# Attention A: probabilities evicted straight from PSUM, one numerator bank, projections and rope in halves

**Trace summary.** One profiled execution on the slowest core, in us unless ns is written; L12 is line 12 of the kernel. 1 busy time (PEld: TensorE's weight loads), 2 busy tenths in 40 slices (PEclk: granted clock), 3 DMA queues, 4 the chain that ended last, 5 costly groups with the idle time before them and its releaser, 6 DMA issues.

```text
span 1199.8 us, 15946 instructions; the slowest of 8 cores (1188.4 to 1199.8 us)
## 1 busy us (share of the span) xinstructions
PE 1086.2 (91%) x5560; PEld 825.2 (69%) x5560; DVE 871.5 (73%) x1554; ACT 609.1 (51%) x1193; POOL 328.4 (27%) x167
## 2 busy tenths in 40 slices
PE   2989999999989989999989998787998999999958
PEld 2856766766766766766766775555886788887747
DVE  7746996997997897887898889985367324745852
ACT  4415665675676676666667578774112101215710
POOL 2112530540440450350351321464023000012510
PEclk9989989989999999998999999888998999998979
DMA  6043042042042142142132034333520202214200
GB/s 212 18 97 86 1 121 73 10 121 70 13 115 59 29 116 52 36 111 56 37 94 71 21 67 109 89 125 95 188 71 1 70 1 95 81 53 104 68 0 36
DMA packets 32334, 86.09 MB, mean 72 GB/s; under 512 B 10462, under 2 KB 11518, under 8 KB 32254
## 3 DMA queue, kind: packets, MB, share of 16 engines
q1 hardware_dynamic: 31966, 84.03, 25.5%
q0 software_dynamic: 288, 1.05, 0.2%
HBM read 47.09 MB, written 10.44 MB: 48 GB/s over the span
## 4 chain that ended last, share of the span: by engine, by line
PE 68%; DVE 20%; POOL 4%; issue 3%; ACT 3%; DMA 2%; SPq 1%; ACTq 0%; DVEq 0%; POOLq 0%
PE banks L1046 18%; PE banks L1775 13%; PE banks L705 7%; DVE prob_lo L686 6%; DVE m_part L605 5%; PE banks L576 4%; PE banks L642 3%; PE banks L444 2%; PE banks L787 2%; PE banks L2009 2%; PE banks L1765 2%; PE banks L2114 2%; PE banks L1199 2%; DVE y L730 1%; PE banks L2083 1%
## 5 line engine op out<-in xcount | busy, mean ns | idle before, releaser
L686 DVE TENSOR_TENSOR prob_lo<-prob,prob_hi 128x512 fp32r<-128x512 f32 x357 | 307.7, 862 | 4.4 <-ACT prob_hi L665 3.7
L665 ACT CAST prob_hi<-prob 128x512 fp32r<-128x512 f32 (+3 forms) x384 | 197.0, 513 | 199.2 <-PE banks L705 194.5
L605 DVE TENSOR_REDUCE m_part<-banks 128x1 f32<-128x512 f32 (+3 forms) x384 | 209.5, 548 | 87.4 <-PE banks L579 60.2
L655 ACT ACTIVATE prob<-banks 128x512 f32<-128x512 f32 (+3 forms) x384 | 187.2, 487 | 21.9 <-DVE prob_lo L686 19.3
L576 PE MATMUL banks<-kst,qst 96*128 96x512 f32 (+3 forms) x384 | 158.2, 415 | 20.7 <-DVE m_part L605 17.1
L705 PE MATMUL banks<-prob_hi,vst 128*96 128x512 f32 (+3 forms) x384 | 146.1, 380 | 23.3 <-DVE prob_lo L686 9.7
L642 PE MATMUL banks<-qst,kst 98*128 98x512 f32 (+3 forms) x384 | 138.3, 360 | 3.3 <-ACT prob L655 3.1
L705 PE MATMUL banks<-prob_lo,vst 128*96 128x512 f32 (+3 forms) x384 | 136.3, 355 | 0.0
L1046 PE MATMUL banks<-xt_hi,wq_hi 128*128 128x512 f32 x336 | 115.2, 418 | 1.7 <-DVE vst L853 1.7
L1046 PE MATMUL banks<-xt_lo,wq_hi 128*128 128x512 f32 x336 | 111.6, 407 | 0.0
L1046 PE MATMUL banks<-xt_hi,wq_lo 128*128 128x512 f32 x336 | 111.0, 406 | 0.0
(11 more groups left out here) (277 smaller groups left out, 2083.9 us busy)
## 6 DMA issues: line engine op xcount, KB each, us to landing
wq_raw<-w_qkv_dram SPq DMA_DIRECT2D x24, 512.0 KB, 4.0
X<-x_in_dram SPq DMA_DIRECT2D x8, 1024.0 KB, 9.5
qst<-srcq_hi SPq DMA_DIRECT2D x64, 128.0 KB, 2.4
kst<-srck_hi SPq DMA_DIRECT2D x64, 128.0 KB, 2.4
w_raw<-w_base_dram SPq DMA_DIRECT2D x12, 512.0 KB, 6.5
qst<-srcq_lo SPq DMA_DIRECT2D x32, 128.0 KB, 2.4
kst<-srck_lo SPq DMA_DIRECT2D x32, 128.0 KB, 2.5
vt<-rd_dram SPq DMA_DIRECT2D x32, 128.0 KB, 2.7
```

The source lines that it names most:

```text
L605: dve.tensor_reduce(m_part[:, j % 2, col:col + 1], max_bank(n)[:, 0:k1 - k0], AX.X, ALU.max).then_inc(SA.max_used, 1)
L655: act.activation(SA.prob[:, k % HA.ring, 0:q1 - q0], main_bank(k)[:, 0:q1 - q0], ACT.Exp, scale=SCALE_A).then_inc(SA.exp_done, 1)
L665: act.copy(SA.phl[0][:, k % HA.ring, 0:q1 - q0], SA.prob[:, k % HA.ring, 0:q1 - q0]).then_inc(SA.hi_done, 1)
L686: eng.tensor_tensor(SA.phl[1][:, k % HA.ring, 0:q1 - q0], SA.prob[:, k % HA.ring, 0:q1 - q0], raw(SA.phl[0][:, k % HA.ring, 0:q1 - q0]), A ...
```

**Starting point.**

| what | value |
|---|---|
| median of 3 runs (lowest, highest) | 1203.62 us (1203.02, 1205.16) |
| span of the profiled execution, slowest core | 1199.8 us |
| spans of the 8 cores | 1188.4 to 1199.8 us |
| granted TensorE clock, mean of each core | 0.944 to 0.957 of full |
| busy: TensorE, VectorE, ScalarE, GpSimd | 1086.2, 871.5, 609.1, 328.4 us |
| chain that ended last: TensorE, VectorE | 68%, 20% |

**Computes.**

```python
q, k, v = split(layernorm(x) @ w_attn.T)          # heads of 32
q, k = rope(q), rope(k)
scores = q @ k.T / sqrt(32), causal
y = softmax(scores) @ v
y += gating * softmax(q @ ak.T / sqrt(1024)) @ av  # ak, av: 10 learned rows, projected by w_attn
x = x + y @ w_proj.T
```

**Change tried.**

- `exp` is written back into the PSUM bank that held the scores. The high part is copied from there, and the remainder is taken from there too, with one operand in PSUM instead of both in SBUF. The f32 probability buffer in SBUF is gone. Score banks go from 2 to 3, the buffers of `hi` and `lo` from 3 to 4.
- All remainders are made by VectorE; in the last group 27 of 48 were made by GpSimd.
- The blocks of a head come in a new order: all blocks of the second half of the queries, then those of the first half. So one PSUM bank holds the numerators of one half at a time (it was two banks). One ScalarE copy takes the whole bank (66 rows: numerator high and low parts, sums) to SBUF, and DMA puts the rows in place. The add of the two numerator parts, which VectorE did for each half of a head (`y`, 32x512), becomes one add of 128x1024 for a group on GpSimd (on VectorE for the last group).
- Each projection is split in two jobs of 512 columns in banks that alternate; q, k, v and rope go in halves, spread over steps 0 to 20, 25 to 34 and 41 to 47 (before: 3 to 9, 12 to 18, 21 to 28). The adapter's products are spread over four steps instead of two.

```diff
     def __init__(self):
-        order = ((0, 1), (1, 1), (7, 1), (0, 0), (2, 1), (6, 1), (3, 1), (2, 0), (5, 1), (4, 1), (1, 0), (3, 0))
+        order = ((0, 1), (7, 1), (1, 1), (6, 1), (2, 1), (5, 1), (3, 1), (4, 1), (0, 0), (3, 0), (1, 0), (2, 0))
         self.main = [(t, max(t * P, h * HALF), (h + 1) * HALF) for t, h in order]
-        order = ((2, 0), (3, 0), (4, 0), (0, 0), (5, 0), (6, 0), (6, 1), (1, 0), (7, 0), (5, 1), (4, 1), (7, 1))
+        order = ((2, 0), (4, 1), (5, 1), (6, 0), (7, 0), (7, 1), (6, 1), (3, 0), (1, 0), (4, 0), (0, 0), (5, 0))
         self.max = [(t, h * HALF, min((h + 1) * HALF, (t + 1) * P), t if h == 0 else 4 + t) for t, h in order]
         self.n = len(self.main)
         self.items = self.n + 1
         self.slots = 4 * self.n
         self.lead = self.n + 6
-        self.ring = 3
-        self.lag = self.ring - 1
+        self.banks = 3
+        self.ring = 4
+        self.lag = 2
         self.last = [max(i for i, c in enumerate(self.main) if c[1] // HALF == h) for h in range(2)]
-        self.result = [(h, self.last[h] + self.lag + 1 - self.n) for h in (1, 0)]
+        self.result = {self.n * j + self.last[h] + self.lag + 1: (j, h) for j in range(4) for h in (1, 0)}
 
 
...
                             mm.then_inc(early_proj, 1)
 
         def main_bank(k):
 
-            return banks[:, 4 + k % 2, :]
+            return banks[:, 4 + k % HA.banks, :]
+
+        y_bank_a = banks[0:VROW, 7, :]
...
-                pe.wait_ge(SA.exp_done, u - 1)
+            if u >= HA.banks:
+                pe.wait_ge(SA.lo_done, u - HA.banks + 1)
             kt, q0, q1 = HA.main[c]
             diag = q0 == kt * P
-            bank = main_bank(k)
+            bank = main_bank(u)
             mm = pe.matmul(bank[:, 0:q1 - q0], kst[:, j % 4, kt * P:(kt + 1) * P], qst[:, j % 4, q0:q1],
                            start=True, stop=True)
             if diag:
                 mm = pe.matmul(bank[:, 0:P], ident16[:], mask_main[:], start=False, stop=True, skip_group_check=True)
             mm.then_inc(SA.st_ready, 1)
 
-        def act_exp(act, g, k, first=False):
+        def act_exp(act, g, k):
 
             kt, q0, q1 = HA.main[k % HA.n]
-            u = HA.slots * (g) + k
+            u = HA.slots * g + k
+            scores = main_bank(u)[:, 0:q1 - q0]
             act.wait_ge(SA.st_ready, u + 1)
-            if not (first and k < HA.ring):
-                wait_lo(act, g, k - HA.ring)
-            act.activation(SA.prob[:, k % HA.ring, 0:q1 - q0], main_bank(k)[:, 0:q1 - q0], ACT.Exp,
-                           scale=SCALE_A).then_inc(SA.exp_done, 1)
-
-        def act_hi(act, g, k, first=False):
+            act.activation(scores, scores, ACT.Exp, scale=SCALE_A).then_inc(SA.exp_done, 1)
+
+        def act_hi(act, g, k):
 
             kt, q0, q1 = HA.main[k % HA.n]
-            u = HA.slots * (g) + k
+            u = HA.slots * g + k
             act.wait_ge(SA.exp_done, u + 1)
-            if not (first and k < HA.ring):
+            if u >= HA.ring:
                 act.wait_ge(SA.pv_done, u - HA.ring + 1)
-            act.copy(SA.phl[0][:, k % HA.ring, 0:q1 - q0], SA.prob[:, k % HA.ring, 0:q1 - q0]).then_inc(SA.hi_done, 1)
-
-        def lo_by_pool(g, k):
...
-        def a_lo(eng, g, k):
+            act.copy(phl[0][:, u % HA.ring, 0:q1 - q0], main_bank(u)[:, 0:q1 - q0]).then_inc(SA.hi_done, 1)
+
+        def dve_lo(dve, g, k):
 
             kt, q0, q1 = HA.main[k % HA.n]
-            u = HA.slots * (g) + k
-            eng.wait_ge(SA.hi_done, u + 1)
-            eng.tensor_tensor(SA.phl[1][:, k % HA.ring, 0:q1 - q0], SA.prob[:, k % HA.ring, 0:q1 - q0],
-                              raw(SA.phl[0][:, k % HA.ring, 0:q1 - q0]),
-                              ALU.subtract).then_inc(a_lo_pool if lo_by_pool(g, k) else SA.lo_done, 1)
-
-        def pe_pv(pe, g, k, first=False):
+            u = HA.slots * g + k
+            dve.wait_ge(SA.hi_done, u + 1)
+            dve.tensor_tensor(phl[1][:, u % HA.ring, 0:q1 - q0], main_bank(u)[:, 0:q1 - q0],
+                              raw(phl[0][:, u % HA.ring, 0:q1 - q0]), ALU.subtract).then_inc(SA.lo_done, 1)
+
...
+        def value_slot(g, j):
+
+            return (4 * g + j) % VSLOTS
+
+        def pe_pv(pe, g, k):
 
             if k < 0:
                 g, k = g - 1, k + HA.slots
             j, c = divmod(k, HA.n)
             kt, q0, q1 = HA.main[c]
             half = q0 // HALF
-            u = HA.slots * (g) + k
-            wait_lo(pe, g, k)
-            v_stat = vst[:, kt, j, :]
-            if c == 0 and j in (0, 3):
-                pe.wait_ge(SA.v_lo, 2 * (g) + (1 if j == 0 else 2))
-            if kt == 0 and not (first and j == 0):
-                pe.wait_ge(SA.y_done, y_index(g, j, half) - 1)
+            u = HA.slots * g + k
+            pe.wait_ge(SA.lo_done, u + 1)
+            if k == 0:
+                pe.wait_ge(SA.v_lo, 2 * g + 2)
+            if kt == 0 and y_index(g, j, half):
+                pe.wait_ge(SA.y_in, y_index(g, j, half))
             for s in range(2):
-                mm = pe.matmul(banks[0:96, 6 + half, q0 - half * HALF:q1 - half * HALF], v_stat,
-                               SA.phl[s][:, k % HA.ring, 0:q1 - q0], start=(kt == 0 and s == 0),
-                               stop=True,
-                               skip_group_check=True)
+                mm = pe.matmul(y_bank_a[:, q0 - half * HALF:q1 - half * HALF], vst[:, kt, value_slot(g, j), :],
+                               phl[s][:, u % HA.ring, 0:q1 - q0], start=(kt == 0 and s == 0),
+                               stop=True, skip_group_check=True)
             mm.then_inc(SA.pv_done, 1)
 
         def y_index(g, j, half):
 
             return 2 * (4 * g + j) + 1 - half
 
-        def act_y(act, g, j, half, first=False):
+        def act_y(act, g, j, half):
 
             n = y_index(g, j, half)
-            act.wait_ge(SA.pv_done, HA.slots * (g) + HA.n * j + HA.last[half] + 1)
-            if not (first and j == 0 and half == 1):
-                act.wait_ge(SA.y_done, n)
-            row = 32 * j
-            act.copy(SA.y_lo[:], banks[32:64, 6 + half, :])
-            act.copy(SA.den[row:row + 32, half * HALF:(half + 1) * HALF], banks[64:96, 6 + half, :]).then_inc(SA.y_tmp, 1)
-
-        def dve_y(dve, g, j, half):
+            act.wait_ge(SA.pv_done, HA.slots * g + HA.n * j + HA.last[half] + 1)
+            if n >= 2:
+                act.wait_ge(SA.y_rows[n % 2], 48 * (n // 2))
+            act.copy(y_out[:, n % 2, :], y_bank_a).then_inc(SA.y_in, 1)
+
+        def sp_y(sp, g, j, half):
 
             n = y_index(g, j, half)
-            dve.wait_ge(SA.y_tmp, n + 1)
-            row = 32 * j
-            dve.tensor_tensor(SA.y[row:row + 32, half * HALF:(half + 1) * HALF], banks[0:32, 6 + half, :], SA.y_lo[:],
-                              ALU.add).then_inc(SA.y_done, 1)
+            sp.wait_ge(SA.y_in, n + 1)
+            if g and j == 0 and half == 1:
+                sp.wait_ge(y_mul, g)
+            heads, cols, at = slice(32 * j, 32 * j + 32), slice(half * HALF, (half + 1) * HALF), 32 * j + 16 * half
+            sp.dma_start(y[heads, cols], y_out[0:32, n % 2, :]).then_inc(SA.y_rows[n % 2], 16)
...
                                c == CC - 1 and (a, x) == PRODUCTS[-1])
 
 
-        Q_SLOTS, K_SLOTS, V_SLOTS = range(3, 10), range(12, 19), range(21, 29)
-        COPY_OUT = (10, 19, 29)
-        ADAPTER_OUT = (39, 40)
-        ROPE_DVE, ROPE_HI = (11, 21), (14, 24)
-        ADAPTER_KEYS_VALUES, ADAPTER_EVICT, ADAPTER_TURN = (31, 32), 33, 35
-        ADAPTER, TURN_V = 38, 42
-        RECIPROCALS, RESULT = 5, 10
-        WEIGHTS, STACKS = (16, 31, 37), (25, 28, 38, 1)
-        DENOMINATORS, STORE, ADAPTER_STORE = 4, 12, 41
-        PROJECTION = 6 * CC
-
-        def pe_a_part(pe, g, p, first=False):
-
-            pe.wait_ge(SA.w_lo, 3 * g + p + 1)
-            if first:
-                return
-            if p == 0:
-                if not first:
-                    pe.wait_ge(SA.v_lo, 2 * (g))
+        PROJECT_AT = {Q0: range(41, 48), Q1: range(0, 7), K0: range(7, 14), K1: range(14, 21), V0: range(25, 30), V1: range(30, 35)}
+        KEYS_VALUES_AT, TURN_KEYS_AT = range(21, 25), 26
+        SCORES_AT, TURN_V_AT = (36, 37), (38, 39)
+        COPY_OUT_AT = {0: Q0, 7: Q1, 14: K0, 21: K1, 30: V0, 35: V1}
+        ADAPTER_EVICT, ADAPTER_OUT_AT = 25, (37, 38)
+        ROPE_DVE_AT, ROPE_HI_AT = (1, 8, 15, 22), (4, 11, 18, 25)
+        ADAPTER_KEYS_DVE, VALUES_AT = 27, (39, 40)
+        RECIPROCALS = 6
+        WEIGHTS, STACKS = (16, 30, 36), (27, 29, 39, 1)
+        DENOMINATORS, STORE, ADAPTER_STORE = 4, 14, 41
+        PROJECTION = 3 * CC
+
+        def rope_count(g, i):
+
+            return (i + 1) // 2 if g == 0 else 4 * g - 2 + i + 1
+
+        def proj_count(g, job):
+
+            part = (Q0, Q1, K0, K1, V0, V1).index(job)
+            return (part + 2) // 2 if g == 0 else 6 * g - 3 + part + 1
+
+        def job_bank(g, job):
+
```

(220 more changed lines are left out.)

256 lines of the change are left out of this document (96 added, 160 removed).

**Predicted.** Before, TensorE was taken to lead while projections run and VectorE in the some 18 other steps; after, TensorE throughout. Seven groups save 45 us together, the last loses 3: about 42 us less, 1160 us, range 1128 to 1198.

**Effect.** Faster: a run takes 4.4% less time than it did.

The changed kernel takes 1152.06 us (median of 4 runs, 1151.69 to 1152.20) against 1203.78 us before; the ratio is 0.9564, with a 95% interval of 0.9544 to 0.9583. All times here are those of undisturbed executions; the run with the probabilities back in SBUF has only two of them, so it is given without an interval.

A forecast was written before the change was run, and what follows sets the result against it.

The forecast's parts named there:

- The remainder becomes a 0.69 us operation: Attention A, steps without projections: each full VectorE remainder, 1079 ns on average before, was put at about 0.69 us.
- VectorE falls to some 65 us a group, TensorE leads with 81 us, 83 to 84 with small stalls: Middle groups: some 18 us less VectorE work; TensorE's projections, 48 steps of 0.85 us and about 6 us of adapter lead.
- Spreading lets TensorE lead throughout: Middle groups: with projections spread over nearly all steps, TensorE should lead throughout, its work not reduced; 83 to 84 us.
- the steps without projections: Attention A's groups before: some 18 steps where VectorE leads, with 1079 ns remainders on average while GpSimd works.
- Seven groups save 6 to 7 us each, together 45 us: Attention A's seven groups with projections: each falls from about 90 us to 83 to 84 us, 45 us together.
- the floor of 81 us: Middle groups after: TensorE's 144 projection products of 0.24 us, 48 steps of 0.85 us and about 6 us for the adapter.
- the group was put at about 90 us: Middle groups before: 467 matmuls each, at 559 and 577 matmuls per 110 us, last about 90 us.
- The last group loses 3 us: Last group, led by VectorE without projections: 27 remainders return from GpSimd, up to 15 us, mostly repaid; 3 us lost.
- The feared slower end: Numerator-bank copy stalls TensorE 64 times, about 1 us each where uncovered; last group loses 15 us; lower clock; near 1215 us.
- the remainder of 2.7 us: Steps without projections before: VectorE's remainder was said to take at times 2.7 us for a merged pair, while GpSimd works.
- The removal of the `y` adds from VectorE: Middle groups: 8 adds of 0.68 us a group gone, counted within some 18 us of VectorE work saved.

**Why the prediction was right.**

The prediction was 1160 us, range 1128 to 1198; measured are 1152.06 us against 1203.78 us before. It counted 42 us of savings; the kernel saved 52, and core 0, whose groups (four heads, 48 steps each) are counted below, 56. Point by point:

- **The remainder becomes a 0.69 us operation, because one operand in PSUM takes it out of GpSimd's way: right, and the main cause.** Full remainders (the low part of one 128x512 block of probabilities) went from 1079 to 680 ns. Counted in the trace of core 1 before, 116 of VectorE's 357 remainders overlapped a GpSimd operation and took 1.49 us on average over all widths, the others 0.54 us; after, 153 overlap and take 0.54 us, like the rest. With GpSimd's operations cut to 8 columns in the kernel before, and the probabilities left in SBUF, it took 1170.05 us against 1202.64 us, and full remainders took 685 ns. So the cause is the collision with GpSimd and not a faster source; in the kernel before it alone was worth 32.6 us. With the probabilities put back in SBUF alone, the changed kernel took 1203.6 to 1204.2 us, 52 us more; part of these 52 us may be due to the three buffers in place of four and to score banks that were still held until the remainder, which was not tried apart. The Trainium skill, page "SBUF — State Buffer", section "Who interferes with whom", says that a VectorE instruction with two SBUF inputs contends with a GpSimd instruction that reads SBUF, and that one with at most one SBUF input (outside the 2-port modes) does not. By the section "SBUF: two separate sides" of the same page of the Trainium skill, whichever of the two starts first gets the shared ports for the whole instruction and the other is fully blocked. The trace agrees: a remainder of 128 columns, 0.28 us when free, ran 2.21 us until 0.16 us behind a GpSimd subtraction, while a subtraction with one operand in PSUM took its 0.69 us during another.
- **VectorE falls to some 65 us a group, TensorE leads with 81 us, 83 to 84 with small stalls: right, both a little high.** In one group VectorE was busy 60.6 us and TensorE 81.4 of 81.6 us; groups 1 to 5 took 82.6 us in the mean.
- **Spreading lets TensorE lead throughout: right, and worth more than the prediction shows.** It treated the steps without projections as one lump (it counted some 18; before, 26 of 48 steps have no projection) and named no share for spreading. With the projections bunched again into about 22 steps of a group and all else as changed, the kernel took 1184 us, so spreading is worth 32 us. With that and the probabilities in SBUF together it took 1238.8 us, so the two losses add.
- **Seven groups save 6 to 7 us each, together 45 us: right in kind, the term was too small.** The seven groups saved 57 us on core 0, 8.1 to 10.7 us in groups 1 to 5. Both ends were a little off. After, the floor of 81 us was reached almost exactly, with no stall on top in groups 3 and 4 (81.6 us). Before, the group was put at about 90 us from the count of matmuls in a stretch, while the first exps of groups 1 to 5 of core 0 lie 92.2 us apart. Part of the difference goes with the clock: before, 40 such groups on the eight cores took 89.9 us in the mean when TensorE was granted 2.4 GHz throughout (3 groups), 90.4 us with 3.4 us at 1.2 GHz (11), 91.3 us with 6.8 us (21) and 92.3 us with 10.2 us (5). The prediction counted no gain from the clock; by these means at most 2.4 of the 9.6 us a group go with it.
- **The last group loses 3 us: right.** It lost 3.4 us on core 0. It is the balance of two larger terms, much as forecast (up to 15 us lost, most of it paid back): 85.3 us before, with GpSimd making 27 of the remainders, 98.5 us with all on VectorE and the probabilities in SBUF, 88.7 us with them in PSUM.
- **The feared slower end, 64 stalls of about 1 us at the single numerator bank and a lower clock, did not come, but the stall is real.** In the changed kernel TensorE's idle time ahead of the product of probabilities and values for that copy is 4.0 us in all (the row below). The prediction set its condition well, "where no projection covers it": over groups 1 to 6 the wait was 0.4 us after, 11.7 us with the projections bunched again and 24.6 us with the probabilities in SBUF as well. The granted clock of a middle group rose from 0.96 to 1.00.

The row of the page after on which the last point rests (busy, mean ns, idle time before and what ended it):

```profile
L699 PE MATMUL banks<-prob_hi,vst 128*66 128x512 f32 (+3 forms) x384 | 134.6, 351 | 5.5 <-ACT y_out L714 4.0
```

One reading of the rows before was wrong without bearing on the sum: the remainder of 2.7 us is not a merged pair but a single one of 128x512, which ran 2.80 us from 262.50 us on.

What the prediction did not see is that the moves around the two edits (one numerator bank, new block order, transfers of results, remainders back from GpSimd) cost time where the two edits are missing: with both undone the kernel took 36 us more than the kernel before. In the changed kernel little of this is left in the middle groups, where TensorE is busy for 81.4 of 81.6 us. The removal of the `y` adds from VectorE, which the prediction counted among the savings, does not show as a gain by itself: with that removal in place and the other two undone, groups 1 to 5 took 93.9 us, against 92.2 us before. The kernel with both undone still held its score banks until the remainder, which before did not, so what the moves cost without that wait is not shown.

**What to carry to other kernels.**

When an elementwise operation of VectorE with both operands in SBUF has a much longer mean than its fastest rows of the same shape, look in the timeline for GpSimd operations that end a fixed time before it ends; giving it one operand in PSUM, or moving one of the two elsewhere, is worth the difference where VectorE leads. Where two engines alternate as the limit within a repeated unit, spread the work of the one over the steps of the other: here the unit then cost the larger of the two sums, 81.6 us for 81.4 us of TensorE, while three banks and four buffers did not level the bunches. Spread work also hides handovers, such as the copy of a single bank. An edit that frees one engine may need room that other edits pay for, so undo parts one at a time and together before crediting the whole to one of them; and when an edit is undone, undo its waits with it, or the run prices them too.

**What was not expected of the hardware.**

A remainder with both operands in SBUF took 685 ns with GpSimd's operations cut short, the same as with one operand in PSUM (680 ns): there was no price for the PSUM operand at 512 columns in f32.

The granted clock of TensorE was 0.96 in a middle group before and 1.00, the 2.4 GHz level throughout, after. On core 0 before, the clock fell to the 1.2 GHz level for 6.8 to 10.2 us of each of groups 1 to 5; each of the ten falls came in or right behind steps without projections, after 4 us in which TensorE was busy for 1.9 to 2.7. One such place (columns: stretch, its length, busy us of TensorE, weight loads, VectorE, ScalarE and GpSimd, granted clock, DMA share, GB/s):

```profile
251.00:255.00 4.00, 4.00 (x40) 3.17 (x39) 2.56 (x4) 2.48 (x8) 1.39 (x2) 1.00 0.28 108
255.00:259.00 4.00, 2.54 (x16) 1.93 (x15) 3.98 (x8) 2.64 (x6) 2.34 (x1) 1.00 0.19 28
259.00:263.00 4.00, 2.65 (x8) 1.19 (x8) 3.77 (x11) 3.19 (x8) 1.85 (x2) 0.63 0.87 240
263.00:267.00 4.00, 4.00 (x15) 2.54 (x13) 3.94 (x5) 2.31 (x5) 1.75 (x1) 0.52 0.29 63
```

After, groups 1 to 6 had none on any core. The busy share of a whole group does not tell it: one group with both edits undone was at 1.00 with TensorE busy 84.5 of 92.9 us, while one before was at 0.96 with 86.8 of 92.0 us. The clock is also not what made the run with the probabilities in SBUF slower than the changed kernel: on core 0 it was 1.00 there in groups 1 to 6 too, and groups 1 to 5 were still about 5 us longer.
